# A megakernel of two Perceiver layers: another order of loads and of work before the first scores, with zero matmuls at the start

## The chip, the cores and the metric

The kernel runs on one core of a Trainium2 chip. The metric is the time of one launch on the device in microseconds, the median of several runs; lower is better.

## The reference

Two layers run on a latent `x` of shape (8, 64, 256). Each has cross attention to a context of 1024 keys per batch, then an attention or memory stage and a mixture of experts. Only the first stage matters here, and of it only the beginning:

```python
q = split(x_q @ Wq.T)          # x_q: normalised x, 8 x 64 tokens, 16 heads of 16
k = split(x_kv @ Wk.T)         # x_kv: ctx_1024, 8 x 1024 x 256
v = split(x_kv @ Wv.T)
scores = jnp.einsum('bhqd,bhkd->bhqk', q, k) / math.sqrt(DK) + bias    # bias: (8, 16, 64, 1024)
p = jax.nn.softmax(scores, axis=-1)
o = jnp.einsum('bhqk,bhkd->bhqd', p, v)
x = x_q + o @ Wo.T
```

## The kernel before

The program is written engine by engine, with semaphores between the engines: what stands in an engine's block is issued in that order, and each wait holds up all that stands behind it. SyncE (SP) issues nearly all DMAs, in the order of its block; they share the same sixteen DMA engines.

Before the loop over batches comes an opening, done once. DVE and ScalarE normalise the 512 tokens (`ln_stats`, `ln_dve`, L318 to L328, into `xn_tok`). TensorE turns them with eight transposes (`tr_pe`, L345), two PSUM banks are evicted into `xnT`, one by DVE (`tr_dve`, L361) and one by ScalarE (`tr_act`, L369). TensorE projects the queries (L708, four matmuls of 512 columns, two records each in the trace). ScalarE scales them (L1284) and casts them to `q_h` (L1287), DVE subtracts to get the low half `q_l` (L1654) and masks both (`queries`, L1574) into `qz_h` and `qz_l`.

Products of 32-bit operands in the first stage are made of three matmuls (`mm3`, L459 to L461): each operand is a rounded high half (`_h`, a cast) and a low half (`_l`, operand minus high half). So the context of a batch, `ctxT0`, two parts of 128x1024, needs `ctx_h` and `ctx_l`; the key and value weights need `wk_h`, `wk_l`, `wv_h`, `wv_l`. For batch 0 ScalarE casts the context (L1274) and Pool subtracts (`context_low`, L611); for the other batches Pool does both (L605, L611). The buffer `ctxT0` is single: the DMA of the next batch's context waits on `a_cl`, the count of low halves that are done (`context_in`, L513).

With the context, `wk_h` and `wk_l` TensorE makes the first keys (`key`, tiles of 512 keys), ScalarE casts them (L1291), DVE subtracts (L1568). Then come the scores (L767), to which DVE adds the bias while it looks for the maximum (L1605), in a buffer `ring` that holds the eight bias tiles of a batch. In the loop ScalarE makes the exponentials (L1303), TensorE transposes them (L778), DVE and ScalarE evict (L1612, L1308), and TensorE multiplies by the values (L790). DVE's L1580 and L1581 prepare the reciprocal sums; both inputs of L1581 are in SBUF.

After its last context Pool issues two DMAs of its own (`cols`, `vecs`) and rests till the second stage. `consts` is a table of 1617 columns; the first 362 are all that the first stage reads. `zero8`, a 128x128 tile of zeros, is set by DVE at the start (L1556, semaphore `c_zero`).

The waits that the text speaks of are these, of the kernel before:

```python
# DVE, after the normalisation
dve.wait_ge(sem("a_wkvh"), 2)
dve.tensor_tensor(wk_l[:], wk0, wide(wk_h[:]), ALU.subtract)...
dve.tensor_tensor(wv_l[:], wv0, wide(wv_h[:]), ALU.subtract)...
# PE, key(b, i, 0, ...)
pe.wait_ge(sem("a_cl"), b * 2 + 2)
```

## Time and profile before

| | |
|---|---|
| median of 3 runs | 895.59 us (895.39 to 897.55) |
| the profiled execution: its time | 890.92 us |
| its span, first to last instruction | 889.1 us |
| mean granted TensorE clock | 0.989 |
| TensorE busy | 833.7 us, 94% of the span |
| DVE, ScalarE, Pool busy | 515.6, 422.0, 105.6 us |

Sums are made against the profiled execution; it lies 4.7 us below the median of the timed runs, 1.8 us of its own time is outside the span. Times in the rows count from the start of the span. An engine row gives its start, how long it lasted (a group: from the first start to the last end), the engine, the line, the operation and the tiles.

### The profile page before, as it was taken

The page shows a single profiled execution, that of the slowest core. Times are in us where ns is not written, and L with a number is a line of the kernel's source. Part 1 is how long each engine was busy: PE and PEld are TensorE (multiplying, and loading weights), DVE is VectorE, ACT ScalarE, POOL GpSimd, SP SyncE. Part 2 cuts the span into 40 slices and gives each one's busy share as a digit, 9 for nine tenths or more (in the row PEclk, how much of TensorE's full clock was granted, in tenths as well). Part 3 has the DMA queues.
Part 4 walks back from the last instruction along what each step waited for, and adds up shares of the span by engine and source line. Part 5 has one row for each costly group of instructions (what it writes and reads, how often), then busy time and mean ns, then how long its engine had stood idle before and what let it go on. Part 6 is the DMA issues. An engine that isn't in the chain of part 4 may idle for free.

```text
span 889.1 us, 20080 instructions
## 1 busy us (share of the span) xinstructions
PE 833.7 (94%) x7892; PEld 675.1 (76%) x7892; DVE 515.6 (58%) x1216; ACT 422.0 (47%) x854; POOL 105.6 (12%) x102
## 2 busy tenths in 40 slices
PE   5999999999889798999999999999989999779997
PEld 3788788888757696888888888886369967568885
DVE  4778878788645656555555555554345632675332
ACT  3657576676652224445455444443465642432221
POOL 2333312340000530000000000000011000400200
PEclk9999999999999899999999999999999999989999
DMA  7446644575090000113213303004516668113970
GB/s 294 188 161 214 237 175 154 167 260 202 2 393 9 3 4 2 59 83 142 87 56 142 115 27 142 0 0 172 206 48 230 243 234 346 83 44 150 366 300 25
DMA packets 25867, 128.13 MB, mean 144 GB/s; under 512 B 2360, under 2 KB 8272, under 8 KB 21712
## 3 DMA queue, kind: packets, MB, share of 16 engines
q1 hardware_dynamic: 24624, 111.51, 33.8%
q0 software_dynamic: 1184, 15.77, 4.4%
q8 instruction: 45, 0.74, 0.3%
q14 instruction: 14, 0.11, 0.0%
HBM read 126.75 MB, written 0.52 MB: 143 GB/s over the span
## 4 chain that ended last, share of the span: by engine, by line
PE 79%; DVE 10%; DMA 5%; issue 3%; ACT 2%; SPq 1%; DVEq 0%; ACTq 0%
PE PS L459 13%; PE PS L460 12%; PE PS L461 12%; PE PS L778 4%; DMA arena<-in_bias 3%; PE PS L1223 3%; PE PS L899 3%; PE PS L1024 3%; PE PS L1235 3%; PE PS L790 3%; PE PS L1043 3%; PE PS L767 3%; PE PS L479 2%; PE PS L1012 2%; PE PS L997 2%
## 5 line engine op out<-in xcount | busy, mean ns | idle before, releaser
L1405 ACT CAST w_h<-arena 128x768 fp32r<-128x768 f32 x64 | 53.4, 836 | 124.7 <-PE PS L461 124.7
L1756 DVE TENSOR_TENSOR w_l<-arena,w_h 128x768 fp32r<-128x768 f32 x64 | 61.2, 958 | 87.1 <-ACT w_h L1405 87.0
L459 PE MATMUL PS<-xnT_h,w_h 128*128 128x512 f32 x256 | 99.7, 390 | 1.4 <-DVE xnT_l L453 1.4
L460 PE MATMUL PS<-xnT_l,w_h 128*128 128x512 f32 x256 | 99.6, 389 | 0.0
L461 PE MATMUL PS<-xnT_h,w_l 128*128 128x512 f32 x256 | 99.6, 389 | 0.0
L1605 DVE CUSTOM_DVE_ANT_0 arena<-PS,arena 128x512 f32<-128x512 f32 x128 | 86.9, 715 | 19.8 <-PE PS L767 17.8
L1303 ACT ACTIVATE arena<-arena 128x1024 f32<-128x1024 f32 x64 | 73.5, 1151 | 11.1 <-DVE arena L1605 11.1
L778 PE MATMUL PS<-consts,arena 128*128 128x128 f32 x512 | 68.3, 277 | 0.7 <-ACT arena L1308 0.4
L778 PEld LDWEIGHTS PS<-consts,arena 128*128 128x128 f32 x512 | 55.9, 141 | 10.6 <-issue 3.6
L1763 DVE TENSOR_TENSOR arena<-PS,arena 128x512 f32<-128x512 f32 x64 | 44.3, 692 | 29.1 <-PE PS L461 27.3
L459 PEld LDWEIGHTS PS<-xnT_h,w_h 128*128 128x128 f32 x256 | 48.0, 188 | 11.7 <-DVE xnT_l L453 1.8
L461 PEld LDWEIGHTS PS<-xnT_h,w_l 128*128 128x128 f32 x256 | 48.1, 188 | 10.1
L460 PEld LDWEIGHTS PS<-xnT_l,w_h 128*128 128x128 f32 x256 | 48.0, 188 | 9.9
L1612 DVE COPY arena<-PS 128x512 f32<-128x512 f32 x64 | 44.0, 688 | 17.0 <-PE PS L778 14.5
L459 PE MATMUL PS<-h_h,w_h 128*128 128x512 f32 x128 | 49.8, 389 | 0.0
L460 PE MATMUL PS<-h_l,w_h 128*128 128x512 f32 x128 | 49.8, 389 | 0.0
L461 PE MATMUL PS<-h_h,w_l 128*128 128x512 f32 x128 | 49.8, 389 | 0.0
L1308 ACT COPY arena<-PS 128x512 f32<-128x512 f32 x64 | 37.3, 584 | 25.6 <-PE PS L778 25.6
L658 POOL COPY tmp_tok<-arena 128x1024 f32 (+1 forms) x4 | 4.2, 1042 | 355.0 <-ACT arena L1445 334.1
L1768 DVE TENSOR_TENSOR h_l<-arena,h_h 128x512 fp32r<-128x512 f32 x64 | 43.8, 684 | 1.4 <-ACT h_h L1415 1.4
L1415 ACT CAST h_h<-arena 128x512 fp32r<-128x512 f32 x64 | 39.5, 617 | 4.8 <-DVE arena L1763 4.8
L1410 ACT ACTIVATE arena<-PS 128x512 f32<-128x512 f32 x64 | 38.3, 598 | 3.3 <-PE PS L461 3.1
(313 smaller groups left out, 1774.7 us busy)
## 6 DMA issues: line engine op xcount, KB each, us to landing
arena<-in_bias SPq DMA_DIRECT2D x64, 512.0 KB, 4.1
arena<-in_wall SPq DMA_DIRECT2D x8, 3072.0 KB, 10.1
arena<-in_wf SPq DMA_DIRECT2D x8, 2052.0 KB, 12.2
hT<-in_ctxT SPq DMA_DIRECT2D x12, 1024.0 KB, 6.6
arena<-in_ctxT SPq DMA_DIRECT2D x4, 1024.0 KB, 6.6
arena<-in_ctxG SPq DMA_DIRECT2D x4, 1024.0 KB, 5.3
hT<-in_ctxG SPq DMA_DIRECT2D x4, 1024.0 KB, 5.1
arena<-in_w SPq DMA_DIRECT2D x2, 1024.0 KB, 6.1
```

Source lines behind the costliest of these rows:

```text
L459: pe.matmul(out, a[0], b[0], start=start, stop=False)
L460: pe.matmul(out, a[0], b[1], start=False, stop=False)
L461: return pe.matmul(out, a[1], b[0], start=False, stop=stop)
L778: last = pe.transpose(PS[:, n, c * P:(c + 1) * P], ring[:, u, (4 * g + c) * P:(4 * g + c + 1) * P], C("ident"))
L1303: act.activation(ring[:, u, :], ring[:, u, :], ACT.Exp, bias=nmax0[:, 1, u:u + 1], scale=-1.0, accum_out=rsum0[:, u:u + 1]).then_inc(sem(" ...
L1405: act.copy(w_h[:, s % 4, :], stage[s // 8 % 2][:, s % 8, :]).then_inc(sem("c_wh"), 1)
L1415: act.copy(h_h[:, s % 4, :], hm[:, s % 2, :]).then_inc(sem("c_hh"), 1)
L1605: dve.tensor_tensor_reduce(out=ring[:, u, c], in0=bank(j), in1=ring[:, u, c], scale=-1.0, scalar=nmax0[:, 0, u:u + 1] if half else 3e38, o ...
L1612: dve.tensor_copy(pT[:, u % 4, 0:4, :].rearrange("p a b -> p (a b)"), bank(tile_bank("T", u, 0)))\
L1756: dve.tensor_tensor(w_l[:, s % 4, :], stage[s // 8 % 2][:, s % 8, :], wide(w_h[:, s % 4, :]), ALU.subtract).then_inc(sem("c_wl"), 1)
L1763: dve.tensor_tensor(hm[:, s % 2, :], bank(2 + s % 2), sg[:, s % 2, :], ALU.mult)\
L1768: dve.tensor_tensor(h_l[:, s % 4, :], hm[:, s % 2, :], wide(h_h[:, s % 4, :]), ALU.subtract)\
```

## The change

The edits are all in the opening, but for the last part of the constants:

- SP: of `consts` only the first 362 columns are loaded at the start. Then come `wk0`, the first context, `wq0`, `wv0`, and the bias tiles. The other 1255 columns are loaded by Pool behind `vecs`, and Pool, ScalarE and DVE wait for them where they waited for `vecs` or read the table.
- TensorE: 16 matmuls of the zero tile, into bank 7, ahead of the transposes.
- Both banks of `xnT` are evicted by DVE. ScalarE casts `wk_h`, the context, and after it `wv_h`.
- Pool subtracts only the first part of context 0, DVE the second. `wv_l` comes after the first two key tiles on DVE.

```diff
--- before.py
+++ after.py
@@ -74,6 +74,7 @@
 
 
 CONST_AT, CONST = const_layout()
+FIRST = CONST_AT["upper"][0]
 NVEC = 8
 V_B2, V_G2, V_BE2, V_BOUT, V_BPROJ, V_LNG, V_LNB, V_RBR = range(NVEC)
 
@@ -498,13 +499,11 @@
         @block.sync
         def _(sp):
             sp.dma_start(x_tok[:], A["x"].rearrange("(t p) d -> p t d", p=P)).then_inc(sem("in_x"), 16)
-            sp.dma_start(consts[:], A["consts"]).then_inc(sem("in_const"), 16)
+            sp.dma_start(consts[:, 0:FIRST], A["consts"][:, 0:FIRST]).then_inc(sem("in_const"), 16)
 
             def w_in(dst, src, s):
                 sp.dma_start(dst, src.rearrange("(k p) n -> p k n", p=P)).then_inc(sem(s), 16)
-            w_in(wq0, A["wq0"], "in_wq0")
-            w_in(wk0, A["wk0"], "in_wkv0")
-            w_in(wv0, A["wv0"], "in_wkv0")
+            w_in(wk0, A["wk0"], "in_const")
 
             def context_in(b, first=False):
                 if not first:
@@ -523,6 +522,8 @@
                   .then_inc(sem(f"a_bias_in{u}"), 16)
 
             context_in(0, first=True)
+            w_in(wq0, A["wq0"], "in_wq0")
+            w_in(wv0, A["wv0"], "in_wkv0")
             for u in range(8):
                 if u == 4:
                     context_in(1)
@@ -605,8 +606,8 @@
                     pool.tensor_copy(ctx_h[i][:, ki], ctxT0[:, ki]).then_inc(sem("a_ch"), 1)
                 context_low(b, i)
 
-            def context_low(b, i):
-                for ki in range(KC):
+            def context_low(b, i, parts=range(KC)):
+                for ki in parts:
                     pool.wait_ge(sem("a_ch"), b * 2 + ki + 1)
                     pool.tensor_tensor(ctx_l[i][:, ki], ctxT0[:, ki], wide(ctx_h[i][:, ki]), ALU.subtract)\
                         .then_inc(sem("a_cl"), 1)
@@ -617,7 +618,7 @@
                                        bcast(bcast(C("half2"), 1, (KC, 2)), 3, (KC, 2, S)), ALU.mult)\
                         .then_inc(sem("a_qz"), 1)
 
-            context_low(0, 0)
+            context_low(0, 0, parts=(0,))
             context(1, 1, first=True)
             pool.wait_ge(sem("a_qz"), 2)
             queries(1, 1)
@@ -631,6 +632,8 @@
             pool.wait_ge(sem("a_ot"), 3)
             pool.dma_start(cols[:], A["cols"]).then_inc(sem("in_vecs"), 16)
             pool.dma_start(vecs[:], A["vecs"].partition_broadcast(P)).then_inc(sem("in_vecs"), 16)
+            pool.dma_start(consts[:, FIRST:], A["consts"][:, FIRST:]).then_inc(sem("in_vecs"), 16)
+            pool.wait_ge(sem("in_vecs"), 48)
 
             def masked(name):
                 return bcast(C(name), 1, (NT, S))
@@ -699,7 +702,10 @@
             pe.sem_inc(sem("c_dn"), 4)
 
 
-            pe.wait_ge(sem("in_const"), 16)
+            pe.wait_ge(sem("c_zero"), 1)
+            for _ in range(16):
+                pe.matmul(PS[:, 7, 0:P], zero8, zero8, start=True, stop=True)
+            pe.wait_ge(sem("in_const"), 32)
             tr_pe(pe, 1, xn_tok)
             pe.wait_ge(sem("in_wq0"), 16)
             pe.wait_ge(sem("tr_sb"), 2)
@@ -1273,12 +1279,12 @@
                 act.wait_ge(sem("a_ctx_in"), 16)
                 act.copy(ctx_h[0][:, ki], ctxT0[:, ki]).then_inc(sem("a_ch"), 1)
 
-            tr_act(act, 1, xnT)
-            act.wait_ge(sem("in_wkv0"), 32)
+            act.wait_ge(sem("in_const"), 32)
             act.copy(wk_h[:], wk0).then_inc(sem("a_wkvh"), 1)
-            act.copy(wv_h[:], wv0).then_inc(sem("a_wkvh"), 1)
             context(0)
             context(1)
+            act.wait_ge(sem("in_wkv0"), 16)
+            act.copy(wv_h[:], wv0).then_inc(sem("a_wkvh"), 1)
             for mo in range(KC):
                 act.wait_ge(sem("a_qps"), mo + 1)
                 act.mul(qT0[:, mo], bank(2 + mo), DK ** -0.5).then_inc(sem("a_qsb"), 1)
@@ -1349,7 +1355,7 @@
             for u in (5, 6, 7):
                 evac(B - 1, u)
 
-            act.wait_ge(sem("in_vecs"), 32)
+            act.wait_ge(sem("in_vecs"), 48)
             dec, lal = cols[:, 12:12 + MH], cols[:, 12 + MH:12 + 2 * MH]
             ed, lg, alpha = small[:, 44:48], small[:, 48:52], small[:, 52:56]
             act.activation(ed, dec, ACT.Exp, scale=-1.0).then_inc(sem("b_functions"), 1)
@@ -1560,7 +1566,9 @@
             dve.wait_ge(sem("in_x"), 16)
             ln_stats(dve, ch, x_tok, range(NT))
             ln_dve(dve, ch, 1, x_tok, xn_tok, sem("tr_src"))
-            tr_dve(dve, 1, xnT)
+            for kc in range(KC):
+                dve.wait_ge(sem("tr_ps"), kc + 1)
+                dve.tensor_copy(xnT[:, kc], bank(kc)).then_inc(sem("tr_sb"), 1)
 
             def key(b, n):
                 c = slice((n % 2) * 512, (n % 2 + 1) * 512)
@@ -1646,17 +1654,21 @@
                 outputs(b, 0)
 
 
-            dve.wait_ge(sem("a_wkvh"), 2)
+            dve.wait_ge(sem("a_wkvh"), 1)
             dve.tensor_tensor(wk_l[:], wk0, wide(wk_h[:]), ALU.subtract).then_inc(sem("a_wkv"), 1)
-            dve.tensor_tensor(wv_l[:], wv0, wide(wv_h[:]), ALU.subtract).then_inc(sem("a_wkv"), 1)
+            dve.wait_ge(sem("a_ch"), 2)
+            dve.tensor_tensor(ctx_l[0][:, 1], ctxT0[:, 1], wide(ctx_h[0][:, 1]), ALU.subtract)\
+               .then_inc(sem("a_cl"), 1)
             for mo in range(KC):
                 dve.wait_ge(sem("a_qh"), mo + 1)
                 ch.add(dve.tensor_tensor(q_l[:, mo], qT0[:, mo], wide(q_h[:, mo]), ALU.subtract))
             ch.sync()
-            dve.wait_ge(sem("in_const"), 16)
+            dve.wait_ge(sem("in_const"), 32)
             queries()
             key(0, 0)
             key(0, 1)
+            dve.wait_ge(sem("a_wkvh"), 2)
+            dve.tensor_tensor(wv_l[:], wv0, wide(wv_h[:]), ALU.subtract).then_inc(sem("a_wkv"), 1)
             batch(0, first=True)
             with dve.Fori(0, B - 2) as i:
                 ch.enter(i, 6)
@@ -1675,7 +1687,7 @@
             dve.wait_ge(sem("b_functions"), 2)
             dve.tensor_scalar_mul(small[:, 60:64], small[:, 48:52], -1.0).then_inc(sem("b_arguments"), 1)
             residual_norm(dve, ch, 2, sem("a2_o"), (0, 1, 2, 3), xn_tok, y_tok, tmp_tok)
-            dve.wait_ge(sem("in_vecs"), 32)
+            dve.wait_ge(sem("in_vecs"), 48)
             turned_dve(dve, 2, xnT, 4, affine=True)
             ch.add(dve.memset(wkT[:, :, :, 0:1], 0.0))
             for i in range(2):
```

On DVE, from its normalisation to the first bias addition, before the change (x2: twice in a row):

```order
L361 COPY xnT<-PS 128x512
L1650 TENSOR_TENSOR wk_l<-arena,wk_h 128x512
L1651 TENSOR_TENSOR wv_l<-arena,wv_h 128x512
L1654 TENSOR_TENSOR q_l<-arena,q_h 128x512 x2
L1574 TENSOR_TENSOR qz_h_55<-q_h,consts 128x256
L1574 TENSOR_TENSOR qz_l_57<-q_l,consts 128x256
L1568 TENSOR_TENSOR kT_l<-PS,kT_h 128x512 x2
L1605 ISA arena<-PS,arena 128x512
```

and with the change:

```order
L1571 COPY xnT<-PS 128x512 x2
L1658 TENSOR_TENSOR wk_l<-arena,wk_h 128x512
L1660 TENSOR_TENSOR ctx_l_51<-hT,ctx_h_49 128x1024
L1664 TENSOR_TENSOR q_l<-arena,q_h 128x512 x2
L1582 TENSOR_TENSOR qz_h_55<-q_h,consts 128x256
L1582 TENSOR_TENSOR qz_l_57<-q_l,consts 128x256
L1576 TENSOR_TENSOR kT_l<-PS,kT_h 128x512 x2
L1671 TENSOR_TENSOR wv_l<-arena,wv_h 128x512
L1613 ISA arena<-PS,arena 128x512
```

A second copy of `xnT` is there, the second part of `ctx_l` stands behind `wk_l`, and `wv_l` has moved from in front of the queries to between the keys and the first L1605 (now L1613).

On ScalarE, from its square root to the first key casts, before:

```order
L338 ACTIVATE small<-small 128x4
L369 COPY xnT<-PS 128x512
L1278 CAST wk_h<-arena 128x512
L1279 CAST wv_h<-arena 128x512
L1274 CAST ctx_h_49<-hT 128x1024 x2
L1284 ACTIVATE arena<-PS 128x512 x2
L1287 CAST q_h<-arena 128x512 x2
```

and with the change:

```order
L339 ACTIVATE small<-small 128x4
L1283 CAST wk_h<-arena 128x512
L1280 CAST ctx_h_49<-hT 128x1024 x2
L1287 CAST wv_h<-arena 128x512
L1290 ACTIVATE arena<-PS 128x512 x2
L1293 CAST q_h<-arena 128x512 x2
```

The copy of `xnT` is gone, and the cast of `wv_h` has moved behind the two casts of the context.

On SP's queue, the loads up to the second context, before:

```order
L500 DMA x_tok<-in_x 128x4x256
L501 DMA consts<-in_consts 128x1617
L504 DMA arena<-in_wq 128x2x256
L504 DMA arena<-in_wk 128x2x256
L504 DMA arena<-in_wv 128x2x256
L513 DMA hT<-in_ctxT 128x2x1024
L521 DMA arena<-in_bias 128x1024 x4
L513 DMA hT<-in_ctxT 128x2x1024
```

and with the change:

```order
L501 DMA x_tok<-in_x 128x4x256
L502 DMA consts<-in_consts 128x362
L505 DMA arena<-in_wk 128x2x256
L512 DMA hT<-in_ctxT 128x2x1024
L505 DMA arena<-in_wq 128x2x256
L505 DMA arena<-in_wv 128x2x256
L520 DMA arena<-in_bias 128x1024 x4
L512 DMA hT<-in_ctxT 128x2x1024
```

The context has moved from sixth to fourth place, with 362 columns of constants and one weight between it and `x`.

## Rows read from the trace of the kernel before

**Rows 1.** The page, its first line.
```profile
span 889.1 us, 20080 instructions
```
**Rows 2.** By stretch: busy us (instructions) by engine, granted clock, DMA share, GB/s.
```profile
5.00:10.00 5.00, 1.94 (x8) 1.56 (x8) 3.62 (x14) 0.66 (x2) 0.00 (x0) 1.00 1.04 387
...
20.00:70.00 50.00, 47.88 (x498) 39.10 (x501) 37.48 (x97) 31.74 (x56) 15.79 (x12) 1.00 0.52 190
...
170.00:220.00 50.00, 50.00 (x570) 42.10 (x572) 40.70 (x106) 32.66 (x59) 9.20 (x8) 1.00 0.61 207
```
**Rows 3.** The chain that ended last, opening: start, length, piece.
```profile
10.37 6.48 PE PS L708 x8
...
20.75 1.07 PE PS L767 x9
```
**Rows 4.** Timeline of TensorE, matmuls and weight loads, opening.
```profile
7.66 1.94 PE L345 MATMUL PS<-consts,xn_tok 128*128 128x128 f32 x8 [7.66 <-DVE xn_tok L328]
...
10.37 6.46 PE L708 MATMUL PS<-xnT,arena 128*128 128x512 f32 x8 [0.77 <-ACT xnT L369]
...
13.06 0.34 PEld L708 LDWEIGHTS PS<-xnT,arena 128*128 128x128 f32 x1 [0.52 <-issue]
13.91 0.34 PEld L708 LDWEIGHTS PS<-xnT,arena 128*128 128x128 f32 x1 [0.52 <-issue]
...
17.43 0.47 PE L459 MATMUL PS<-ctx_h,wk_h 128*128 128x512 f32 x1 [0.60 <-POOL ctx_l L611]
```
**Rows 5.** Timeline of DVE, opening.
```profile
1.31 0.17 DVE L1556 MEMSET small<- 128x128 f32 x1 [1.31 <-PEq L2008]
...
7.11 1.38 DVE L328 TENSOR_SCALAR xn_tok<-x_tok,small 128x256 f32<-128x256 f32 x4
9.43 0.69 DVE L361 COPY xnT<-PS 128x512 f32<-128x512 f32 x1 [0.94 <-PE PS L345]
...
18.01 1.29 DVE L1654 TENSOR_TENSOR q_l<-arena,q_h 128x512 fp32r<-128x512 f32 x2 [5.42 <-ACT q_h L1287]
...
20.01 0.68 DVE L1568 TENSOR_TENSOR kT_l<-PS,kT_h 128x512 fp32r<-128x512 f32 x1
21.08 0.69 DVE L1568 TENSOR_TENSOR kT_l<-PS,kT_h 128x512 fp32r<-128x512 f32 x1 [0.39 <-ACT kT_h L1291]
21.93 0.69 DVE L1605 CUSTOM_DVE_ANT_0 arena<-PS,arena 128x512 f32<-128x512 f32 x1 [0.16 <-PE PS L767]
```
**Rows 6.** Timeline of ScalarE, the casts of the first context.
```profile
11.50 1.99 ACT L1274 CAST ctx_h<-hT 128x1024 fp32r<-128x1024 f32 x2 [0.24 <-DMA hT<-in_ctxT]
```
**Rows 7.** Timeline of Pool, opening.
```profile
12.63 4.65 POOL L611 TENSOR_TENSOR ctx_l<-hT,ctx_h 128x1024 fp32r<-128x1024 f32 x2 [12.17 <-ACT ctx_h L1274]
22.46 2.03 POOL L605 CAST ctx_h<-hT 128x1024 fp32r<-128x1024 f32 x2 [5.18 <-DMA hT<-in_ctxT]
```
**Rows 8.** The second context's DMA, issued at 17.38: KB, us to landing.
```profile
hT<-in_ctxT SPq DMA_DIRECT2D x1, 1024.0 KB, 5.0
```
**Rows 9.** Timeline of TensorE in the fourth stage.
```profile
640.29 1.98 PE L997 MATMUL PS<-xnT,arena 128*128 128x512 f32 x4
...
652.24 3.81 PE L1024 MATMUL PS<-arena 128*128 128x128 f32 x32 [1.72 <-ACT arena L1445]
```
**Rows 10.** L1581: all of them (ns min/median/max); one of DVE's; Pool beside it.
```profile
L1581 DVE TENSOR_TENSOR arena<-arena,consts x16: 291/293/2395, 38.1 to 240.3; 128x128 f32<-128x128 f32 x16
...
78.38 2.39 DVE L1581 TENSOR_TENSOR arena<-arena,consts 128x128 f32<-128x128 f32 x1
...
75.90 4.72 POOL L611 TENSOR_TENSOR ctx_l<-hT,ctx_h 128x1024 fp32r<-128x1024 f32 x2
```
**Rows 11.** By stretch, as rows 2, in the second stage.
```profile
299.50:303.00 3.50, 1.03 (x26) 0.82 (x23) 3.43 (x9) 0.75 (x2) 2.70 (x4) 0.96 0.00 0
303.00:306.30 3.30, 2.50 (x46) 2.35 (x46) 1.55 (x3) 0.74 (x2) 2.78 (x5) 0.50 0.02 5
```
**Rows 12.** Timeline of Pool, between the first and the second stage.
```profile
298.58 0.75 POOL L640 TENSOR_TENSOR arena<-arena,consts 128x256 f32<-128x256 f32 x1 [105.61 <-DVE arena L1729]
```

## The prediction

> **What bounds the kernel now.** I read the page first: the span is 889.1 us [rows 1], beside a timed median of 895.59 us. The table by stretch shows what a change at the very start can be worth. Between 20 and 70 us, in the attention over the eight batches, TensorE is busy 47.88 of 50 us [rows 2], so once the first batch runs, the kernel goes at TensorE's pace. What the opening saves or loses moves everything behind it by the same amount, unless a later stage waits for something that did not move. No load of the opening is such a thing: the batch loop's loads are issued when TensorE's own semaphores say so.
>
> So I followed the chain of waits only up to the first score matmul (L767), which starts at 20.75 us [rows 3]. The longest piece on it is L708, the projection of the queries: eight matmul records from 10.37 us, 6.46 us long [rows 3, 4]. Their weight loads start at 13.06 and 13.91 us, 0.85 us apart. A matmul of the same shape later in the kernel (L997) takes 1.98 us for four records [rows 9]; L708 takes 3.23 us per four. So L708 runs at the lower of TensorE's two levels, 1.2 GHz, nearly to its end, though the printed granted clock says 1.00 there. The L345 transposes before it, eight in 1.94 us, about 0.22 us apart [rows 4], are as slow as that too: they keep TensorE going to 9.60 though their last tile is there at 8.49 [rows 5]. After L708 ends at 16.83 us the chain goes through ScalarE (scale and cast), then DVE: the low halves of the queries at 18.01, the masked queries, the low half of the first keys at 20.01, and the scores at 20.75 [rows 3, 5]. From the end of L708 to the scores that is 3.92 us. A second branch ends nearly level with it: the context lands, ScalarE casts it from 11.50 [rows 6], Pool subtracts from 12.63 for 4.65 us, to 17.28 [rows 7], and the key matmuls (L459) start at 17.43 after 0.60 us of waiting for that [rows 4]. Both branches must come forward for a gain.
>
> **The branch of the context.** Ahead of the context's DMA the change takes out 1255 columns of constants (0.643 MB) and two weights of 0.262 MB, together 1.167 MB. The queues move 387 GB/s in this stretch [rows 2], so that is 3.0 us. ScalarE's cast, now at 11.50 us after a wait of 0.24 us for this DMA [rows 6], begins at about 8.5. Pool's start is 1.13 us behind it [rows 6, 7], so 9.65; one half there takes 4.65 / 2 = 2.33 us, to 12.0. DVE gets the other half. The slope between its 128x128 form (0.29 us, [rows 10]) and its 128x512 form (1.29 us for two, 0.61 us apart, [rows 5]) gives 1.2 to 1.3 us for 1024 columns. But DVE has wk_l in front of it, ready to start at 10.1 us, while Pool subtracts. Rows 10 show what such a meeting does: DVE's L1581, normally 0.29 us, took 2.39 us when it began at 78.38 inside Pool's two L611 of 75.90 to 80.62, and ended 0.15 us after them. Both inputs of L1581 are in SBUF, as wk_l's are. DVE's operations on PSUM don't show this. So I let wk_l wait for Pool: it ends at 12.0 + 0.15 + 0.4 = 12.5, and the second half of the context at 13.8. The branch ends at 13.8 in place of 17.28 (12.1 if the two don't block each other). The Trainium skill says the same ("SBUF — State Buffer", "Who interferes with whom"): a DVE instruction with two SBUF inputs contends with a GpSimd instruction that reads SBUF, and the later one blocks fully. By that rule too the branch ends at 13.8; were it not so, at 12.1. Either is ahead of the other branch.
>
> **The branch of the queries.** xn_tok is finished at 8.49 us [rows 5], and nothing ahead of it moves. What moves is the clock. The change puts 16 matmuls of zeros at the start, released by the memset of 1.31 us [rows 5]. Sixteen matmuls are 32 records (L708's four show as eight). L1024, of the same shape, takes 3.81 us for 32 at the higher level, 0.114 us each [rows 9]; at the lower level that doubles to 0.228, or 7.3 us for all. So TensorE works without a gap from 1.5 us to between 5.2 (all at the higher level) and 8.85 us (all at the lower). In the trace of before the clock rose while L708 ran: at 0.85 us apart its eight records would not be through by 16.83 (the last would only start at 10.37 + 7 x 0.85 = 16.3 and last 1 us). That was 6 us of steady work; the zeros and transposes give 7 us of it before L708. I take it that TensorE is at 2.4 GHz by 8.5 us. The transposes then end just behind their last tile: 8.49 plus two at 0.11 us apart and 0.3 to finish, 8.9 in place of 9.60. DVE evicts both halves from 8.9, two operations of this length in 1.29 us as at 18.01 [rows 5], to 10.2, and L708 starts at 10.3 with the semaphore, as now: the saving on the transposes pays for the second eviction. ScalarE's eviction, removed, was beside DVE's. wq0 now lands behind the context, about 9.1 us, still before 10.3. At 2.4 GHz L708 takes 1.98 us for four records [rows 9] and 0.43 us (half of 0.85) for each of the other four, 3.7 us, and ends at 14.0, where now it is 16.83. **That is 2.8 to 2.9 us, and the context's branch (13.8) just fits under it.** Without the higher clock it would be nothing.
>
> From there the 3.92 us to the scores are the same instructions on ScalarE and DVE, so the scores start at 17.9.
>
> **Edits that I cost at nothing, with their covers.** wv_l now stands between kT_l of the second key tile and the first L1605. In the trace of before kT_l starts at 20.01, and the second at 21.08 because its keys came late; L1605 starts at 21.93 on TensorE's scores [rows 5]. The keys now start at once after L708, 0.60 us earlier against it, so the second kT_l follows the first at 20.62 in the old time, wv_l fills 21.23 to 21.9, and L1605 still starts at 21.93. Without that cover it costs 0.45 to 0.6 us. wv_h is behind the two context casts on ScalarE and ends near 11, before ScalarE is wanted for the queries. The upper constants on Pool's queue are issued after its last context; the next thing Pool does is at 298.58, after 105.61 us idle [rows 12]. So the new wait and about 1 us of issue are covered by a hundred microseconds. Their 0.643 MB takes 1.7 us of the queues at 387 GB/s: at most that delays one bias tile. I take zero, with 1.7 as the upper end, because TensorE is busy 50.00 of 50 us from 170 to 220 us, where it falls [rows 2].
>
> The sum is -2.9 us: profile span 889.1 to 886.2 and median **895.6 - 2.9 = 892.7 us**. The profiled execution's own time, 1.8 us over its span, lies 4.7 us below the median; I carry the difference, not the level. A measurement tells about 0.3% (2.7 us) from no change, so this is only just beyond.
>
> **Rivals.**
> *Clock high, but wv_l is caught behind Pool.* The second context's DMA is issued when both low halves are there, at 13.8 in place of 17.4. It took 5.0 us from issue to landing [rows 8], so Pool starts at about 18.9, and wv_l at 14.0 + 4.4 = 18.4 (21.23 less 16.83 is 4.4). It gets in 0.5 us ahead. If the load lands a little early, wv_l, and all L1605 behind it on DVE, wait for one cast (1.0 us, half of 2.03, [rows 7]), at worst for one subtraction (2.4). Result: -0.5 to -2.0, 893.6 to 895.1. Chance 0.14.
> *The clock does not hold.* Between transposes and L708 TensorE is idle for 1.3 us, and before that it works in pieces. After 1.03 us of work in 3.50 the granted clock fell to 0.50 [rows 11]. Mine is denser (over half busy), which speaks against this, and pauses of over a microsecond, as there, speak for it. L708 then ends at 16.8, and DVE's masked queries and wv_l fall at 19.3 and 22.9 by the rows' distances, inside Pool's work on the second context from 18.9. One cast and one subtraction are waited for, 0.7 and 1.2 to 2.3 us on top of the order of before. L1605 starts 2 to 3 us later than at 21.93: 897.5 to 898.6, **slower**. It decides from the point where L708 ends after about 15 us. If the zeros never raise the clock, it is another 1.5 us worse, as 7.3 us of them reach into the transposes. Chance 0.09. The Trainium skill ("TensorE: Matmul & The Clock Gate", "What's actually happening") has the throttled state as the default which activity releases; it also says that the moment varies from run to run. By that the gain is not the same in each run: in before too, L708 may have risen earlier than in this trace.
> *Given back later.* L1581 already meets Pool's subtraction in the loop and costs DVE 2.1 us there; if the new order shifts Pool against DVE, this or the late constants can take 1 to 2 us. Result -1 to -2, 893.6 to 894.6. Chance 0.07.
> *More gained.* The same shift the other way: one meeting of L1581 and Pool less is up to 2.1 us more, 890.6 to 892. Chance 0.08.
>
> **The numbers.** The forecast has 0.62, and its own range is 891.4 to 893.9, since in both kernels the moment of the rise may move. Some six tenths of it lie beyond 2.7 us; with the chance that more is gained this gives faster 0.45. The rest of the forecast (0.25), the caught wv_l and the giving back give same 0.46; slower is 0.09. The range for 8 in 10 is 890.5 to 895.6.
>
> **What would show it.** In the profile after: weight loads of L708 0.43 us apart and its end at 14.0; context cast at 8.5; wk_l on DVE stretched to about 2 us; scores (L767 of before) at 17.9; wv_l 0.7 us long and not 2; then every later stage 3 us earlier. The prediction is wrong if L708 is still 0.85 us apart, if L1605 waits for DVE's own wv_l, or if the batches' lengths change.

## The result, and the profile after

The changed kernel takes 893.39 us (median of 12 runs, 889.55 to 895.27), the kernel before, beside it on the same chip, 897.05 us (12 runs, 894.69 to 903.05). The ratio of the two is 0.9952, 95% interval [0.9933, 0.9972]: a small gain, 0.28 to 0.67%, but clear of no change. A second comparison gives 892.93 us (11 runs, before 896.23) and 0.9967 [0.995, 0.9985]. The profiled execution took 891.09 us. The page's first line of the changed kernel, beside [rows 1], shows nothing of that gain:

```profile
span 889.3 us, 20146 instructions
```

So the gain has to be followed stage by stage. The opening in the trace of the changed kernel, TensorE and two of the weight loads of the query projection (L714, before L708):

```profile
1.54 5.54 PE L707 MATMUL PS<-small 128*128 128x128 f32 x32 [1.54 <-DVE small L1562]
7.61 1.32 PE L346 MATMUL PS<-consts,xn_tok 128*128 128x128 f32 x8 [0.53 <-DVE xn_tok L329]
10.55 3.70 PE L714 MATMUL PS<-xnT,arena 128*128 128x512 f32 x8 [1.63 <-DMA arena<-in_wq]
...
12.38 0.19 PEld L714 LDWEIGHTS PS<-xnT,arena 128*128 128x128 f32 x1 [0.24 <-issue]
12.81 0.19 PEld L714 LDWEIGHTS PS<-xnT,arena 128*128 128x128 f32 x1 [0.24 <-issue]
...
14.52 0.47 PE L460 MATMUL PS<-ctx_h,wk_h 128*128 128x512 f32 x1 [0.27 <-DVE ctx_l L1660]
...
18.18 0.51 PE L773 MATMUL PS<-kT_h,qz_h 32*128 32x512 f32 x4 [0.64 <-DVE kT_l L1576]
```

The reader is to see three things beside [rows 4]. The zeros (L707) keep TensorE going from 1.54 to 7.08 us, and the eight records behind them take 1.32 us where they took 1.94. The weight loads of the projection are 0.43 us apart, half of 0.85: L714 runs at the higher level and takes 3.70 us where it took 6.46. And the scores (L773) start at 18.18 us in place of 20.75. DVE, ScalarE and Pool beside [rows 5 to 7]:

```profile
8.85 1.29 DVE L1571 COPY xnT<-PS 128x512 f32<-128x512 f32 x2 [0.42 <-PE PS L346]
10.06 0.68 DVE L1658 TENSOR_TENSOR wk_l<-arena,wk_h 128x512 fp32r<-128x512 f32 x1
11.83 2.55 DVE L1660 TENSOR_TENSOR ctx_l<-hT,ctx_h 128x1024 fp32r<-128x1024 f32 x1 [1.09 <-ACT ctx_h L1280]
...
17.44 1.44 DVE L1576 TENSOR_TENSOR kT_l<-PS,kT_h 128x512 fp32r<-128x512 f32 x2
18.79 0.68 DVE L1671 TENSOR_TENSOR wv_l<-arena,wv_h 128x512 fp32r<-128x512 f32 x1
19.39 0.69 DVE L1613 CUSTOM_DVE_ANT_0 arena<-PS,arena 128x512 f32<-128x512 f32 x1
...
9.81 1.99 ACT L1280 CAST ctx_h<-hT 128x1024 fp32r<-128x1024 f32 x2 [2.37 <-DMA hT<-in_ctxT]
...
10.93 2.36 POOL L612 TENSOR_TENSOR ctx_l<-hT,ctx_h 128x1024 fp32r<-128x1024 f32 x1 [10.47 <-ACT ctx_h L1280]
20.52 2.02 POOL L606 CAST ctx_h<-hT 128x1024 fp32r<-128x1024 f32 x2 [7.23 <-DMA hT<-in_ctxT]
```

The context landed at 9.8 us, not at 8.5, so `wk_l` was through before Pool began. DVE's half of the context, released at 11.8, met Pool instead and took 2.55 us, to 14.38, 1.1 us past Pool's end at 13.29. The chain that ended last in the changed kernel (start, length, piece) goes through just that, no longer through the projection, up to 14.39 us:

```profile
2.27 7.51 DMA hT<-in_ctxT
...
9.81 2.00 ACT ctx_h L1280 x2
...
11.83 2.56 DVE ctx_l L1660
```

The two branches end at 14.25 us (L714) and 14.39 us (`ctx_l`). The first scores are 2.6 us earlier, the last scores 4.0 us (223.9 against 227.9), the start of the last stage 4.4 us (803.9 against 808.3), and at the end of the span all of it is gone. The first scores (18.18 us) still hang on the queries: DVE makes the low half of the first keys at 17.44, straight behind the masked queries. The context's branch, through the keys, sets the second key tile and with it the first bias addition (L1613), at 19.39 us where it was at 21.93. The groups of one line of the last stage (L1203, before L1197; first and last start) show where, in the trace of after:

```profile
L1203 PEld LDWEIGHTS PS<-pick,xnT_h x32: 186/188/193, 803.9 to 864.9; 128*128 128x128 f32 x32
```

and in the trace of before:

```profile
L1197 PEld LDWEIGHTS PS<-pick,xnT_h x32: 186/188/193, 808.3 to 864.8; 128*128 128x128 f32 x32
```

The same 32 loads take 61.0 us after and 56.5 before. The first experiment asks which of the two is the rule.

### The profile page after: what moved, and what is told of

It reads as the page before. It is cut to its first block, busy times and chain, and to the rows that moved or that the text cites. A ratio compares the mean times of both kernels' runs of the same rounds, so it can differ in the third digit from the quotient of the medians.

```text
span 889.3 us, 20146 instructions
## 1 busy us (share of the span) xinstructions
PE 838.4 (94%) x7924; PEld 680.0 (76%) x7924; DVE 517.6 (58%) x1218; ACT 421.5 (47%) x853; POOL 103.8 (12%) x102
## 4 chain that ended last, share of the span: by engine, by line
PE 83%; DVE 9%; DMA 3%; ACT 2%; issue 2%; SPq 1%; DVEq 0%; ACTq 0%
PE PS L460 13%; PE PS L462 13%; PE PS L461 13%; PE PS L784 6%; PE PS L1229 3%; PE PS L905 3%; PE PS L796 3%; PE PS L773 3%; PE PS L1030 3%; PE PS L1241 3%; PE PS L1049 3%; PE PS L480 2%; PE PS L1018 2%; PE PS L1003 2%; DMA arena<-in_bias 2%
## 5 line engine op out<-in xcount | busy, mean ns | idle before, releaser
L1613 DVE CUSTOM_DVE_ANT_0 arena<-PS,arena 128x512 f32<-128x512 f32 x128 | 86.8, 715 | 19.2 <-PE PS L773 18.0
L460 PEld LDWEIGHTS PS<-xnT_h,w_h 128*128 128x128 f32 x256 | 48.0, 188 | 11.8 <-DVE xnT_l L454 1.8
```

Of the source, the lines that this page charges most:

```text
L460: pe.matmul(out, a[0], b[0], start=start, stop=False)
L1613: dve.tensor_tensor_reduce(out=ring[:, u, c], in0=bank(j), in1=ring[:, u, c], scale=-1.0, scalar=nmax0[:, 0, u:u + 1] if half else 3e38, o ...
```

## The experiments

In each the numbers are of one profile, and the ratio is of the timed runs to the kernel before on the same chip.

**before_again.** The kernel before, unchanged, one more profile.

> The kernel before, once more, for a second trace. Theory A (the gain is made in the opening and in the attention batches, about 4 us, and is there in each run; the last stage differs by chance): first scores at 20.75 us within 0.5, last batch's first scores near 228 us, and the last stage (from the first L1197 to the end) may be anything from 81 to 86 us. Rival B (the last stage of the kernel before is always the shorter one, 81 us, and that of the changed kernel always 85): the last stage is 81 us again.

```profile
10.38 5.21 PE L708 MATMUL PS<-xnT,arena 128*128 128x512 f32 x8 [0.77 <-ACT xnT L369]
17.43 0.47 PE L459 MATMUL PS<-ctx_h,wk_h 128*128 128x512 f32 x1 [1.84 <-POOL ctx_l L611]
```

The same 32 loads of the last stage take 61.4 us in the second profile of before. From the first of these loads to the start of DVE's last addition it is 81.2 to 81.6 us in all eleven other profiles of this study, of before and of nine other kernels, and 76.8 only in the first profile of before. So the equal spans come from one odd execution of before, and not from anything the change does late. The traces show where the 5 us lie, in the matmuls of L1223, 128 in a group. The fourth group, in the first profile of before and in the second:

```profile
839.55 3.90 PE L1223 MATMUL PS<-hT,arena 128*64 128x64 f32 x128
```

```profile
840.17 2.12 PE L1223 MATMUL PS<-hT,arena 128*64 128x64 f32 x58
842.63 0.39 PE L1223 MATMUL PS<-hT,arena 128*64 128x64 f32 x6 [0.34 <-issue]
843.36 2.10 PE L1223 MATMUL PS<-hT,arena 128*64 128x64 f32 x64 [0.34 <-issue]
```

In the second TensorE stands twice within a group, with nothing in the profile that it waits for. In each of the eleven profiles that comes six times, 2.0 to 2.2 us in all, and the second to fifth groups together last 4.5 to 4.8 us longer than in the odd one, which has none of it. Why that execution was spared stays open. The same profile shows the other unsteady thing: the clock rose sooner and L708 took 5.21 us, yet the keys began at 17.43 us to the hundredth as in [rows 4], since they wait for Pool. The scores came at 20.46 us. So a projection that is faster alone brings 0.3 us at the scores and no more.

**no_zeros** takes the zero matmuls out of the changed kernel and leaves the rest.

```diff
-            pe.wait_ge(sem("c_zero"), 1)
-            for _ in range(16):
-                pe.matmul(PS[:, 7, 0:P], zero8, zero8, start=True, stop=True)
```

> The changed kernel without the 16 matmuls of zeros. Clock theory: the query projection runs at the lower level again, 0.85 us a record, from 10.6 to about 17, and first scores come at 20.9 or later; with wv_l then behind Pool's cast of the second context (Pool starts at 20.5) the first bias addition is 0.5 to 1 us later still: 2.7 to 4 us slower than the changed kernel, level with before within 0.3%. Rival (the order of loads and the split of the low halves bring the gain, the zeros nothing): within 0.5 us of the changed kernel.

TensorE, DVE and Pool in its opening:

```profile
10.91 6.65 PE L711 MATMUL PS<-xnT,arena 128*128 128x512 f32 x8 [1.26 <-DVE xnT L1568]
...
20.41 1.26 DVE L1579 TENSOR_TENSOR qz_l<-q_l,consts 128x256 fp32r<-128x256 f32 x1
...
22.79 2.67 DVE L1668 TENSOR_TENSOR wv_l<-arena,wv_h 128x512 fp32r<-128x512 f32 x1
25.38 0.68 DVE L1610 CUSTOM_DVE_ANT_0 arena<-PS,arena 128x512 f32<-128x512 f32 x1
...
20.17 2.40 POOL L606 CAST ctx_h<-hT 128x1024 fp32r<-128x1024 f32 x2 [6.59 <-DMA hT<-in_ctxT]
22.53 5.15 POOL L612 TENSOR_TENSOR ctx_l<-hT,ctx_h 128x1024 fp32r<-128x1024 f32 x2
```

The same kernel in one stretch, columns as [rows 2]:

```profile
24.00:27.00 3.00, 1.75 (x5) 0.83 (x3) 3.00 (x6) 1.20 (x2) 3.00 (x2) 0.50 0.08 31
```

Ratio 1.0008 [0.9987, 1.0029]; median 895.17 us. By the ratio the whole gain is gone. The runs fall in two groups: eight lie at 894.3 to 895.7 us, about 1 us below the median of before beside them (896.23), and four at 898.6 to 903.6. The profile is of the longest of the four. The projection takes 6.65 us again. That pushes DVE into Pool's second context: `qz_l` takes 1.26 us where it takes 0.42, `wv_l` 2.67 where it takes 0.68, and the first bias addition starts at 25.38 us where it starts at 19.39. TensorE, kept waiting (2.01 us before the scores), then falls to its lower level (granted clock 0.50 in the row). In this trace the first L1581 comes at 43.92 us, in after at 35.53: 8.4 us later. The medians of the timed runs, 895.17 here and 892.93 for the changed kernel on the same chip, are only 2.2 us apart, so this profile is a bad case. It shows the mechanism of the prediction's slower rival, with its places right. Whether the eight shorter runs have these meetings in a milder form or not at all is not shown, and beside before the kernel is level, not slower.

**zeros_only** is the other way round: the kernel before with only the zero matmuls added.

> The kernel before with the 16 matmuls of zeros alone. Two-branch theory: the projection ends near 14, but the key matmuls still start at 17.4 behind Pool's low halves, and the first scores come at 20.2 to 20.5: 0.2 to 0.5 us gained, not to be told from before. Rival (the clock alone is the gain): first scores near 18, ratio 0.995 to 0.997.

Timeline of TensorE:

```profile
9.74 3.67 PE L711 MATMUL PS<-xnT,arena 128*128 128x512 f32 x8 [0.77 <-ACT xnT L369]
17.42 0.76 PE L459 MATMUL PS<-ctx_h,wk_h 128*128 128x512 f32 x1 [4.01 <-POOL ctx_l L611]
17.98 0.63 PE L460 MATMUL PS<-ctx_l,wk_h 128*128 128x512 f32 x1
18.41 0.63 PE L461 MATMUL PS<-ctx_h,wk_l 128*128 128x512 f32 x1
```

By stretch:

```profile
15.00:18.00 3.00, 0.58 (x2) 0.52 (x3) 2.99 (x2) 0.49 (x1) 2.27 (x1) 0.62 0.23 93
18.00:21.00 3.00, 3.00 (x9) 2.32 (x8) 1.21 (x4) 0.59 (x1) 0.00 (x0) 0.50 0.77 259
```

Ratio 0.9998 [0.998, 1.0015]. The total is as expected, the way in the trace is not. The projection is fast and over at 13.4 us. Then TensorE is idle for 4.01 us, till Pool has the context at 17.3, and the keys come at the lower level, 0.43 us apart where they are 0.23 apart in after. The scores start at 22.7 us, two microseconds *later* than before. In this trace the clock, raised early and then left idle, costs more than it gave. The timed runs don't show these two microseconds: they would be a ratio of 1.0022, above the interval's end. So either the fall does not come in each run, or something behind it gives part back; neither was tried.

**bridged** puts 14 more zero matmuls into that idle stretch, behind the query projection:

```diff
+            for _ in range(14):
+                pe.matmul(PS[:, 7, 0:P], zero8, zero8, start=True, stop=True)
```

> The kernel before with the 16 zero matmuls at the start and 14 more between the query projection and the first keys, where with the first 16 alone TensorE was idle for 4.0 us and came back at the lower level. Clock theory: the keys run 0.23 us apart and the first scores come at 20.3 in place of 22.7. Rival (something other than the idle time lowered the clock): keys 0.43 us apart again, scores at 22.5 or later.

```profile
13.23 3.29 PE L715 MATMUL PS<-small 128*128 128x128 f32 x28
17.41 0.47 PE L459 MATMUL PS<-ctx_h,wk_h 128*128 128x512 f32 x1 [0.89 <-POOL ctx_l L611]
17.71 0.39 PE L460 MATMUL PS<-ctx_l,wk_h 128*128 128x512 f32 x1
17.95 0.40 PE L461 MATMUL PS<-ctx_h,wk_l 128*128 128x512 f32 x1
```

Same start of the keys, now 0.23 us apart, and the scores at 20.44 us, 2.3 us before those of zeros_only. The two microseconds lost in that trace were the clock, and the idle stretch was their cause. This kernel was run once, for its trace, so it has no ratio.

**pool_both** gives both low halves of the first context back to Pool, in the changed kernel.

```diff
-            context_low(0, 0, parts=(0,))
+            context_low(0, 0)
 # and of DVE's block:
-            dve.wait_ge(sem("a_ch"), 2)
-            dve.tensor_tensor(ctx_l[0][:, 1], ctxT0[:, 1], wide(ctx_h[0][:, 1]), ALU.subtract)\
-               .then_inc(sem("a_cl"), 1)
```

> The changed kernel, but Pool subtracts both low halves of the first context and DVE none. If both branches must come forward: Pool works from 10.9 to 15.6, the key matmuls start at 15.8 in place of 14.5, the first scores at 18.8 in place of 18.2, so 0.6 us of the 2.5 is lost; q_l on DVE may wait 0.2 us for Pool. Rival (the split of the halves gives nothing, the queries alone set the scores): first scores at 18.2 again. In the median 0.6 us can't be told from the changed kernel; the trace decides.

```profile
10.88 4.66 POOL L612 TENSOR_TENSOR ctx_l<-hT,ctx_h 128x1024 fp32r<-128x1024 f32 x2 [10.42 <-ACT ctx_h L1280]
...
15.69 0.47 PE L460 MATMUL PS<-ctx_h,wk_h 128*128 128x512 f32 x1 [1.48 <-POOL ctx_l L612]
...
23.18 0.51 PE L773 MATMUL PS<-kT_h,qz_h 32*128 32x512 f32 x4 [1.93 <-DVE arena L1613]
```

And by stretch:

```profile
24.00:27.00 3.00, 3.00 (x11) 2.33 (x8) 2.67 (x7) 1.24 (x2) 3.00 (x2) 0.52 0.30 122
```

The keys start 1.2 us later than in after. The scores, at 18.69 us, are only 0.5 us later, since they hang on the queries, but that is not the price. DVE's first bias addition is 1.1 us later (20.51 for 19.39). So TensorE waits 1.93 us for the second scores where it waited 1.33, and then falls to its lower level (granted clock 0.52 from 24 to 27 us; 1.00 in after). The first L1581 comes at 37.96 us, 2.4 us behind after (35.53) and level with before (38.08). The timed runs say the same: 895.67 us, ratio 0.999 [0.9974, 1.0007], beside 891.69 and 891.77 us for mask_psum and opening2 on the same chip. Its twelve runs spread widely, four at 891.65 to 893.0 and eight at 894.5 to 897.6. So without DVE's half of the context nothing of the gain can be measured. That the fall of the clock is the cause in the timed runs too is not shown, there is one profile.

**after_again** is the changed kernel once more, run beside no_zeros and zeros_only.

> The changed kernel, once more, for a second trace and a ratio. Theory A: first scores at 18.2, -2.5 us to before; the batch lengths differ from the first trace by under 1 us in sum; the ratio is 0.994 to 0.997; the last stage varies. Rival B: the last stage is 85 us again and sends back what the opening gained. Rival C (the 1.4 us gained between the second and the fifth batch is chance): the first scores of the last batch are then at 225 to 226 and not at 223.9.

The opening repeats itself: zeros for 6.71 us, L714 from 10.78 for 3.70 us, scores at 18.40. The attention behind it does not: from the first to the last scores it takes 210.4 us, in the first profile 205.7. One stall of DVE and then TensorE tells how such a difference comes about. In the chain of after_again for that stretch (start, length, piece), and then in TensorE's timeline:

```profile
66.28 9.75 DMA arena<-in_bias
...
76.59 0.12 DVE arena L1613
```

```profile
77.34 0.50 PE L773 MATMUL PS<-kT_h,qz_h 32*128 32x512 f32 x4 [2.71 <-DVE arena L1613]
```

A bias tile queued behind the next context took 9.75 us to land, DVE waited for it, and TensorE stood for 2.71 us. All its waits for L1613 between 20 and 240 us are 6.3 us here and 2.4 in after. So 3.9 of the 4.7 us are such waits. They fall otherwise in each execution: the profiles of the other kernels, none edited in the loop but for the mask below, have 205.3 to 211.5 us. A stage after the opening cannot be judged from one profile to better than that. In this one the last scores come at 228.8 us, behind the 227.9 and 226.6 of the two profiles of before, though the first came 2.1 to 2.4 us ahead.

**mask_psum** copies the mask table that L1581 reads into an unused part of a PSUM bank, so that the operation has only one input in SBUF.

```diff
-  dve.tensor_tensor(rdiag, bcast(rinv0, 2, (4, 32)), bcast(C("pair32"), 1, (4, 32)),
+  dve.tensor_tensor(rdiag, bcast(rinv0, 2, (4, 32)), bcast(PS[:, 7, 256:288], 1, (4, 32)),
+  dve.tensor_copy(PS[:, 7, 256:288], C("pair32"))      # once, ahead of queries()
```

> The changed kernel with the mask that the reciprocal sums are multiplied by held in a free part of PSUM bank 7, so that this DVE operation (L1581 of before) has one input in SBUF in place of two. If it waits for Pool's subtraction because both read SBUF: all 16 last 0.3 us, from first to last first-scores it takes 205 us or less in place of 205.7 to 210.4, 1 to 4 us gained on the changed kernel, ratio to before 0.991 to 0.996. Rival (the wait is of the engines' semaphores or of the write): it still lasts 1 to 2.4 us in the batches where Pool works. Rival (the wait is real but TensorE hides it): 0.3 us each and the batches are as long as before.

All sixteen of them (ns min/median/max), first in after, then in mask_psum:

```profile
L1589 DVE TENSOR_TENSOR arena<-arena,consts x16: 291/292/2224, 35.5 to 236.4; 128x128 f32<-128x128 f32 x16
```

```profile
L1589 DVE TENSOR_TENSOR arena<-arena,PS x16: 286/286/288, 37.7 to 239.6; 128x128 f32<-128x128 f32 x16
```

And one row of mask_psum's TensorE timeline:

```profile
10.93 5.40 PE L714 MATMUL PS<-xnT,arena 128*128 128x512 f32 x8 [1.89 <-DMA arena<-in_wq]
```

The stretching is gone in every batch, though Pool still subtracts beside it (the operation of 78.44 us lies within Pool's of 74.52 to 79.24). From 20 to 235 us, fifteen of these operations, DVE spends 4.3 us on them, in after 12.7. The time hardly shows it: 891.69 us, ratio 0.9958 [0.9943, 0.9973], and attention 206.8 us. So most of these 8.4 us was off TensorE's path: beside the changed kernel's 0.9952 and 0.9967 no gain can be told. The last row is a chance find: in this one profile, with 0.99 and 1.89 us of idle time in front, L714 ran mostly at the lower level (5.40 us, granted clock 0.50 from 12 to 14 us), and the scores started at 20.3. That execution took 897.63 us, 5.9 over the kernel's median. It is the rival in which the clock does not hold, seen once in the nine profiles of kernels with the zeros. The rival's other half did not follow: `wv_l`, at 20.80, still got in ahead of Pool's cast at 21.23.

**opening2** changes the opening of the changed kernel again: `wq0` is loaded ahead of the context, ScalarE evicts one bank of `xnT` behind `wk_h`, and DVE alone makes both low halves of the first context, so that Pool is out of its way.

```diff
-            context_low(0, 0, parts=(0,))
-            dve.wait_ge(sem("a_ch"), 2)
-            dve.tensor_tensor(ctx_l[0][:, 1], ctxT0[:, 1], wide(ctx_h[0][:, 1]), ALU.subtract)...
+            for ki in range(KC):
+                dve.wait_ge(sem("a_ch"), ki + 1)
+                dve.tensor_tensor(ctx_l[0][:, ki], ctxT0[:, ki], wide(ctx_h[0][:, ki]), ALU.subtract)...
```

This is Pool's and DVE's part of the edit; `...` stands for the `.then_inc` of a line.

> The changed kernel with wq0 ahead of the context, one bank of xnT evicted by ScalarE again (idle at that time), and both low halves of the context on DVE. The projection starts at 9.7 in place of 10.55 and ends at 13.4; the context lands at 10.5, its halves are done by 14.1; first scores at 17.3, 0.9 us earlier than in the changed kernel. Rival (the context's branch then sets the start, since it lands 0.7 us later): first scores at 18.0 or later.

TensorE and DVE:

```profile
9.86 3.67 PE L713 MATMUL PS<-xnT,arena 128*128 128x512 f32 x8 [0.77 <-ACT xnT L370]
13.69 0.47 PE L460 MATMUL PS<-ctx_h,wk_h 128*128 128x512 f32 x1 [0.16 <-DVE ctx_l L1659]
...
11.18 2.36 DVE L1659 TENSOR_TENSOR ctx_l<-hT,ctx_h 128x1024 fp32r<-128x1024 f32 x2 [0.88 <-ACT ctx_h L1279]
```

DVE alone does two halves in 2.36 us, less than the 2.55 it needed for one beside Pool. Scores at 17.45 us, 0.7 before after. Ratio 0.9966 [0.9953, 0.998], median 891.77 us, of five runs: level with the changed kernel within what the runs can tell.

**best** has the edits of opening2 and mask_psum together, and **best_fill** adds to it, between the transposes and the projection:

```diff
+            for _ in range(5):
+                pe.matmul(PS[:, 7, 0:P], zero8, zero8, start=True, stop=True)
```

> The kernel with both edits: the query weights ahead of the first context with both low halves of it on DVE, and the mask table of the reciprocal sums read from PSUM. Theory: the first puts the scores at 17.4 to 17.5 (0.7 us ahead of the changed kernel), unless the clock falls before the query projection; the second keeps DVE's operation on the reciprocal sums at 0.29 us, where it took 1.0 to 2.4 us in the seven batches in which Pool subtracts. TensorE waits for DVE only in some batches, so not the whole 7 to 12 us of DVE's stretched time comes back: attention from first to last scores 204 to 206.5 us, and a ratio to the kernel before of 0.993 to 0.9955. Rival: DVE's stretched operation is off the path in every batch; then the ratio is that of the first edit alone, 0.9966, and the attention stays at 205.7 or longer. A second rival is that the memory of the unedited operation is not the point and that it is still stretched.

> As the kernel with both edits, and five more matmuls of zeros (ten records, 1.1 us at the higher level, 2.3 at the lower) between the transposes and the wait for the query weights. Theory: in one profile of the kernel with the mask in PSUM the clock was at its lower level during the query projection after an idle stretch of 1.89 us in front of it, in the others (1.3 to 1.6 us idle) it was not; if such falls are part of what spreads the timed runs, the filling takes them away: query projection 3.7 us, scores at 17.4 to 17.6, median 0 to 1 us below that of the kernel without filling and fewer runs far above it. Rival: the falls come from something else (the moment at which the clock first rises), or the gap never matters here; then medians and spread are the same, and if the extra matmuls run at the lower level they delay the projection by up to 0.9 us.

best: 891.63 us, 0.9957 [0.9941, 0.9973], scores at 17.59, attention 206.5 us. best_fill: 892.48 us, 0.9964 [0.9947, 0.998], scores at 17.75, attention 207.0 us. Neither is told from the changed kernel (0.9952 and 0.9967). The rival fits best: the mask adds nothing that can be measured to opening2's 0.9966. The filling did not move the median by more than the runs scatter, and delayed the start of the projection from 9.90 to 10.11 us. In its profile the context also landed 0.7 us later (ScalarE's cast at 10.88 for 10.16), and the first bias addition came at 19.33 us, hardly sooner than in after (19.39). Whether it prevents falls like that of mask_psum stays open, since best had none either.

## Why the prediction was right, and where its numbers were off

- **What bounds.** Right by the timed runs: an opening that is 2.1 to 2.6 us shorter in the traces gives 3.0 to 4.3 us, and three kernels that lack a part of it (no_zeros, zeros_only, pool_both) give nothing that can be measured. The profiles alone would not have shown it. In the first pair 2.6 us at the scores lived on as 4.0 us at the last scores and 4.4 us at the last stage; in the second pair 2.1 us turned into 2.2 us *late* at the last scores. Both lie within the scatter of the attention.
- **The clock.** Right, and necessary: the projection took 3.70 us as worked out (3.7), and no_zeros loses all. The zeros ended at 7.08 us (the bounds were 5.2 and 8.85). The transposes ended at 8.93, the sum had 8.9. What failed by 0.25 us is the start of L714, 10.55 for 10.3: the eviction was done, but `wq0`, expected at 9.1 us, landed at 10.5 and came last. That the clock holds over the 1.3 us of idle time was left to a chance of 0.09; it held over 1.63 us here and fell once in the nine profiles.
- **The branch of the context.** The term mis-sized most is the landing: bytes over rate gave 8.5, it was 9.8 us. What failed is in the main the 387 GB/s. In the changed kernel, by stretch:

```profile
3.00:5.00 2.00, 2.00 (x11) 2.00 (x11) 0.35 (x2) 0.00 (x0) 0.00 (x0) 1.00 1.13 364
5.00:7.00 2.00, 2.00 (x18) 1.89 (x17) 1.60 (x9) 0.48 (x2) 0.00 (x0) 1.00 0.81 248
```

In before the same stretches had 407 and 377 GB/s. That is (43 + 129 GB/s) x 2 us = 0.34 MB less, 0.9 us at 387, of the 1.3. The zeros are not the cause. The eight profiles with the new order of loads have 335 to 374 and 248 to 351 GB/s there (no_zeros among them, 356 and 266), the four with the old order 406 to 411 and 374 to 377 (zeros_only among them, 409 and 374). So it goes with the new order; what in that order does it was not tried. Nor is it always these two microseconds: after_again has 335 and 351, and its context landed later still, at 10.04 us. There 2.70 MB had been moved by that time, where `x`, the constants, `wk0` and the context are 2.02 MB, so 0.68 MB of loads issued behind the context went ahead of its end (0.43 MB in after, 0.36 in before). The sum had no term for that. So the meeting with Pool moved from `wk_l` to DVE's half of the context, and cost the branch 1.1 us (DVE ends that much behind Pool's 13.29) where I had 1.7 (13.8 less 12.1). I had 13.8 for the end of the branch, it was 14.39: 1.3 late by the landing, 0.6 won back at the meeting, 0.1 elsewhere. And it, not the projection, set the start of the keys, by 0.14 us. The Trainium skill's rule ("SBUF — State Buffer", "Who interferes with whom"), that the shared ports are an exclusive lock and the one that issues later is fully blocked, fits these rows: of DVE's 2.55 us 1.1 lie behind Pool's end, and 1.2 is the operation's own length (half of 2.36 us in opening2). mask_psum agrees too: with one input in PSUM the stretching ends.
- **Both branches must move.** Right: zeros_only (projection early, context late), no_zeros (context early, projection late) and pool_both (context's branch 1.2 us later than in after) each give nothing that can be measured, 0.9998, 1.0008 and 0.999, and together they give 0.9952 to 0.9967. The gain is not a sum of two parts. What the prediction did not have is how pool_both loses it: not at the first scores, but by TensorE's wait before the second ones and the clock behind it.
- **wv_l, wv_h, late constants at nothing.** Right in after: `wv_l` 0.68 us at 18.79, L1613 at 19.39. It got in 1.7 us ahead of Pool's next cast at 20.52, not 0.5 ahead, for Pool's start, too, was later than my 18.9. The late constants are issued at 189.5 us and nothing waits for them.
- **The slower rival.** Its mechanism, DVE's queries and `wv_l` falling inside Pool's second context, was shown by no_zeros, at the places named, in a profile of the longest of its runs. Its price was put at 1.9 to 3 us over before, the timed runs show 0.7 us, from -1.2 to +2.6.
- **Size.** Forecast -2.9 us. Measured -4.3 (0.48% of 895.6), interval -2.5 to -6.0; the second comparison gives -3.0. The sum is inside both. In part that is luck: the traces have 2.6 and 2.1 us at the first scores, not 2.9, and what makes the timed gain larger than that is not shown. The forecast median of 892.7 us was met (893.39 and 892.93) although before, in the first comparison, had 897.05 us and not the 895.59 from which the forecast started.

## What to carry to other kernels

When two branches end level, an edit to one of them brings nothing, and can cost: price the pair. Follow an edit past the first instruction that it should bring forward: in pool_both 0.5 us there were 2.4 us a few waits later. Dummy matmuls that lift TensorE's clock pay only if real work follows at once; look for the wait behind the work they speed up, and move that first. A small constant copied to PSUM once takes a DVE operation out of Pool's way, but that pays only where TensorE waits for the operation.

## What the runs showed of the hardware that was not expected

- After 4.01 us without a matmul (zeros_only) the keys ran at the lower level, granted clock 0.62 and then 0.50, though the projection ahead of them had run at the higher one. The same came after 2.01 us (no_zeros, at 22.32), 1.93 us (pool_both, at 23.18) and 1.89 us (mask_psum, at 10.93). It did not come after 2.71 us (after_again, at 77.34), 1.95 us (bridged, at 107.19) or 1.84 us (before_again, at 17.43), granted clock 1.00 behind each. The clearest case lies in the fourth stage, which no edit here touches: in all twelve profiles TensorE waits 2.10 us ahead of the same matmuls (L1024 of before, at 658.15). In eight they are then 0.11 us apart, granted clock 1.00; in four (after_again, no_zeros, pool_both, mask_psum) many of them are 0.21 apart, granted clock 0.86 to 0.87 over the next 12 to 14 us. Those four are the longest of the profiled executions, 896.80 to 903.64 us. So the length of the idle stretch alone does not decide it.
- The rise varies too: L708 of the kernel before took 6.46 us in one profile and 5.21 in the other. The Trainium skill ("TensorE: Matmul & The Clock Gate", "What's actually happening") has the moment of the rise vary from run to run; these rows agree.
- Pool's CAST holds up DVE too, not only its subtraction: `qz_l` 1.26 us for 0.42 inside the cast of 20.17 us in no_zeros. Pool itself lost little in such meetings (2.36 to 2.56 us for half of 4.65).
- The last stage, changed in no kernel here, takes 76.8 us in one execution and 81.2 to 81.6 in eleven others, the granted clock of the whole kernel before being the same within 0.003 (0.989 and 0.992). The difference is TensorE standing six times within the groups of L1223 with nothing that the profile shows it waiting for. No run here says why.
